# Gates in front, chunk products by halves, growth and within-chunk products inside the recurrence

### Which function is being tuned?

```python
q = _causal_conv_silu(h @ Wq, conv_q_w).reshape(b, t, H, Kd)
k = _causal_conv_silu(h @ Wk, conv_k_w).reshape(b, t, H, Kd)
v = _causal_conv_silu(h @ Wv, conv_v_w).reshape(b, t, H, Vd)
q = _l2norm(q) * Kd ** (-0.5)
k = _l2norm(k)
g = -jnp.exp(A_log) * jax.nn.softplus(h @ Wa + dt_bias)
beta = jax.nn.sigmoid(h @ Wb)
def step(S, inp):                      # scanned over the tokens
    q_t, k_t, v_t, g_t, b_t = inp
    S = S * jnp.exp(g_t)[..., None, None]
    kv = jnp.einsum('bhk,bhkv->bhv', k_t, S)
    delta = (v_t - kv) * b_t[..., None]
    S = S + k_t[..., :, None] * delta[..., None, :]
    o = jnp.einsum('bhk,bhkv->bhv', q_t, S)
    return (S, o)
gate = (h @ Wg).reshape(b, t, H, Vd)
o = _rmsnorm(o, o_norm_w) * jax.nn.silu(gate)
enc = o.reshape(b, t, VAL_DIM) @ Wo
x = x + enc
x_out = jax.nn.gelu(_layernorm(x) * ln2_g @ W2 + b2) + x
```

### What was edited?

- The gate projection (two matmuls of 128x256) moves from the recurrence to the front, beside the value projections, into the unused halves of their banks; the two SiLUs of the gates go with it, the first in the place of a one-element SiLU that loaded ScalarE's table.
- In the front the matmuls on zeros change from 14 + 4 + 3 + 4 of 128x512 in bf16 to 2 of 128x512, one of 128x384 and one of 128x256 in float32, and those ahead of the decay sums go.
- The squared norms of the keys go to bank 7, so that the products of keys and queries no longer wait until they are read; `k_len`, their root, is computed on GpSimd as soon as they are there, not between two products of the value side.
- VectorE builds nl as (kk x d_s) x constant instead of kk x (decay x constant x s), with one operation over all blocks fewer, and d_s ahead of it.
- The products of wk with the keys, the growth, p_t and q_eff are done by halves (one tile of 128 tokens each); the second half of the growth and both halves of the products within chunks stand between steps of the recurrence.
- The two products with W2 and the bias go from around the end of the recurrence to behind the output projection.

```diff
@@ -50,7 +50,7 @@
 
 SOFTPLUS = (5.50358094e-04, 10.13883097, 43.73341739, -6.16973863, 41.54714912)
 
-KEEP = {"first": 14, "h1": 4, "ms": 3, "decay": 4, "y": 10, "h": 36}
+KEEP = {"first": 2, "y": 10, "h": 36}
 JUNK = 256
 FRONT_JUNK = 512
 
@@ -112,6 +112,7 @@
         wo = late[:, WO_AT:WO_AT + HV // P * D].rearrange("p (c f) -> p c f", f=D)
         w2 = late[:, W2_AT:]
         idle = sb("idle", [P, FRONT_JUNK], BF16)
+        idle_wide = sb("idle_wide", [P, FRONT_JUNK])
         const = {name: cst[:, at] for name, at in CONST.items()}
         in4_past4 = cst[:, CONST["minus_in4"].start:CONST["past4"].stop]
         first = {name: first_sb[:, at] for name, at in FIRST.items()}
@@ -172,7 +173,7 @@
         def blocks(name):
             return sb(name, [P, NT, H, C])
 
-        a_diag, decay, decay_low, d_s = (blocks(n) for n in ("a_diag", "decay", "decay_low", "d_s"))
+        a_diag, decay, decay_low, d_s, m_up = (blocks(n) for n in ("a_diag", "decay", "decay_low", "d_s", "m_up"))
         n_low, n2_low, g_low, g2_low, g4_low, y2_up, u_inv = (
             blocks(n) for n in ("n_low", "n2_low", "g_low", "g2_low", "g4_low", "y2_up", "u_inv"))
 
@@ -181,8 +182,6 @@
             both = sb(name, [P, NT, H, 2 * C])
             return both, both[:, :, :, 0:C], both[:, :, :, C:]
 
-        decay_nl, _, _ = pair("decay_nl")
-        ds_nl, _, _ = pair("ds_nl")
         nl, n_up, l_up = pair("nl")
         me, m1_up, e_up = pair("me")
         gx, g_up, x4_up = pair("gx")
@@ -372,6 +371,8 @@
 
             pool.wait_ge(padded, CONV + 1)
             pool.wait_ge(const_in, 16)
+            pool.wait_ge(ssk_taken, 1)
+            power(col(k_len), col(n2k), plus_half[:, :]).then_inc(klen_ready, 1)
             pool.wait_ge(nl_ready, NT)
             pool.tensor_tensor(flat(e_up), flat(n_up), per_block(const["eye"]), ALU.add).then_inc(e_ready, 1)
 
@@ -388,8 +389,6 @@
             pool.wait_ge(gamma_ready, 1)
             pool.tensor_tensor(rhs[:, :, :, VD:].rearrange("p t h e -> p (t h) e"), flat(k_tok), spread(col(gamma), KD), ALU.mult)\
                 .then_inc(rhs_ready, 1)
-            pool.wait_ge(ssk_taken, 1)
-            power(col(k_len), col(n2k), plus_half[:, :]).then_inc(klen_ready, 1)
             pool.wait_ge(klen_ready, 1)
             for t in range(NT):
                 pool.wait_ge(vtok_ready, t + 1)
@@ -432,7 +431,7 @@
         @block.scalar
         def _(act):
 
-            act.wait_ge(idle_ready, 1)
+            act.wait_ge(idle_ready, 2)
             act.activation(spare[:, 0:1], idle[:, 0:1], ACT.Exp)
             act.wait_ge(first_in, 16)
             act.activation(nega[:, :], first["A_log"], ACT.Exp).then_inc(nega_ready, 1)
@@ -453,8 +452,13 @@
             act.activation(acc_q[:, :], bank[:, 7, 0:T], ACT.Identity, scale=taps(TAP_Q, CONV - 1)).then_inc(tap_ready, 1)
             act.wait_ge(g_ready, 1)
             act.activation(a_dec[:, :, :], g_log[:, :, :], ACT.Exp, scale=-1.0).then_inc(a_ready, 1)
-            act.activation(spare[:, 1:2], idle[:, 0:1], ACT.Silu)
-
+
+            def gate_of(t):
+                act.wait_ge(gates_mm, t + 1)
+                act.activation(gate[:, t, :, :], bank[:, 6 - t, T:T + HV].rearrange("p (h v) -> p h v", h=H), ACT.Silu).then_inc(gate_ready, 1)
+
+            act.wait_ge(v_mm, 1)
+            gate_of(0)
             act.wait_ge(k_conv, 1)
             act.activation(kq[:, 0, :], acc[:, :], ACT.Silu).then_inc(k_ready, 1)
             act.wait_ge(k_ready, 1)
@@ -469,10 +473,12 @@
                     act.activation(taps_v[:, f, i, lag:], src[:, 0:T - lag], ACT.Identity, scale=taps(TAP_V, f * CONV + i)).then_inc(taps_v_ready, 1)
 
             act.wait_ge(v_mm, 2)
+            act.wait_ge(gates_mm, NT)
             act.activation(v_raw[:, :], bank[:, 5, 0:T], ACT.Copy).then_inc(vraw_ready, 1)
             value_taps(0, bank[:, 6, 0:T], range(CONV))
             act.wait_ge(ktok_mm, 1)
             act.activation(k_tok[:, :, :, :].rearrange("p t h e -> p (t h e)"), bank[:, 4, 0:NT * P], ACT.Copy).then_inc(ktok_ready, 1)
+            gate_of(1)
             act.wait_ge(vraw_ready, 1)
             value_taps(1, v_raw, range(CONV))
             act.wait_ge(gamma_ready, 1)
@@ -493,24 +499,23 @@
                 act.wait_ge(wk_mm, t + 1)
                 act.activation(wk[:, t, :, :].rearrange("p h e -> p (h e)"), bank[:, 4 + t, 0:H * (VD + KD)], ACT.Copy).then_inc(wk_ready, 1)
             act.wait_ge(grow_mm, 1)
-            act.activation(grow[:, :, :].rearrange("p (t c) v -> p c t v", c=CT),
-                           bank[:, 4:8, 0:NT * VD].rearrange("p c (t v) -> p c t v", t=NT), ACT.Copy).then_inc(grow_ready, 1)
+            act.activation(grow[:, 0:CT, :], bank[:, 4:8, 0:VD], ACT.Copy).then_inc(grow_ready, 1)
 
             act.wait_ge(wxs_ready, 1)
             act.activation(w_abs[:, :], w_xs[:, :], ACT.Abs, scale=LIFT).then_inc(wabs_ready, 1)
-            for t in range(NT):
-                act.wait_ge(gates_mm, t + 1)
-                act.activation(gate[:, t, :, :], bank[:, 6 + t, 0:HV].rearrange("p (h v) -> p h v", h=H), ACT.Silu).then_inc(gate_ready, 1)
+            act.wait_ge(grow_mm, 2)
+            act.wait_ge(qeff_ready, NT)
+            act.activation(grow[:, CT:, :], bank[:, 0:CT, NT * 2 * C:NT * 2 * C + VD], ACT.Copy).then_inc(grow_ready, 1)
             act.activation(spare[:, 2:3], idle[:, 0:1], ACT.Gelu)
             act.wait_ge(o_mm, 1)
             act.activation(osq[:, 0:2, :, :], bank[:, 0:2, 0:NT * VD].rearrange("p h (t v) -> p h t v", t=NT), ACT.Square).then_inc(osq_half, 1)
             act.wait_ge(gated_half, 1)
             act.activation(osq[:, 2:4, :, :], bank[:, 2:4, 0:NT * VD].rearrange("p h (t v) -> p h t v", t=NT), ACT.Square).then_inc(osq_half, 1)
-            act.wait_ge(w2_mm, 1)
-            act.activation(w2c_cb[:, :, :].rearrange("p k f -> p (k f)"), bank[:, 7, 0:2 * D], ACT.Copy).then_inc(w2c_ready, 1)
             for k in (1, 0):
                 act.wait_ge(og_mm, 2 - k)
                 act.activation(ogT[:, k, :, :].rearrange("p t k -> p (t k)"), bank[:, 5 - k, 0:NT * P], ACT.Copy).then_inc(ogT_ready, 1)
+            act.wait_ge(w2_mm, 1)
+            act.activation(w2c_cb[:, :, :].rearrange("p k f -> p (k f)"), bank[:, 5, 0:2 * D], ACT.Copy).then_inc(w2c_ready, 1)
             for t in range(NT):
                 act.wait_ge(x1_mm, t + 1)
                 act.activation(x1T[:, t, :], bank[:, 2 + t, 0:P], ACT.Copy).then_inc(x1T_ready, 1)
@@ -562,12 +567,17 @@
                 for _ in range(n):
                     mm(bank[:, b, 512 - size:], idle[:, 0:P], idle[:, 0:size], start=True, stop=True)
 
-            pe.wait_ge(idle_ready, 1)
-            keep_warm(KEEP["first"], 3, FRONT_JUNK)
+            def keep_warm_wide(n, b, size):
+
+                for _ in range(n):
+                    mm(bank[:, b, 512 - size:], idle_wide[:, 0:P], idle_wide[:, 0:size], start=True, stop=True)
+
+            pe.wait_ge(idle_ready, 2)
+            keep_warm_wide(KEEP["first"], 3, FRONT_JUNK)
             pe.wait_ge(h1_ready, NT)
-            keep_warm(KEEP["h1"], 3, FRONT_JUNK)
+            keep_warm_wide(1, 3, 384)
             pe.wait_ge(ms_ready, 1)
-            keep_warm(KEEP["ms"], 3, FRONT_JUNK)
+            keep_warm_wide(1, 3, 256)
             pe.wait_ge(const_in, 16)
             for t in range(NT):
                 pe.wait_ge(hr_ready, t + 1)
@@ -588,26 +598,26 @@
             def values(f):
                 return mm(bank[:, 6 - f, 0:T], value_sb[:, f * P:(f + 1) * P], now, start=True, stop=True)
 
-            def gates(t, k):
-                of = slice(k * P, (k + 1) * P)
-                return mm(bank[:, 6 + t, of], now[:, t * P:(t + 1) * P], gate_in["g"][:, of], start=True, stop=True)
-
+            def gates(t):
+                return mm(bank[:, 6 - t, T:T + HV], now[:, t * P:(t + 1) * P], gate_in["g"], start=True, stop=True)
+
+            pe.wait_ge(gate_in_in, 16)
+            gates(0).then_inc(gates_mm, 1)
             pe.wait_ge(value_in, 16)
             values(0).then_inc(v_mm, 1)
             values(1).then_inc(v_mm, 1)
-
-            keep_warm(KEEP["decay"], 3, FRONT_JUNK)
+            gates(1).then_inc(gates_mm, 1)
             pe.wait_ge(e_ab_ready, 2)
             pe.wait_ge(adiag_ready, 1)
             mm(bank[:, 4, 0:NT * H * C], chunk_ones[:, :], a_diag[:, :, :, :].rearrange("p t h i -> p (t h i)"), start=True, stop=True)
             mm(bank[:, 4, NT * H * C:NT * H * C + NT * H], chunk_first[:, :], col(a_dec), start=True, stop=True).then_inc(a_mm, 1)
 
             pe.wait_ge(ksq_ready, 1)
+            pe.wait_ge(q_conv, 1)
             for i in range(NT):
-                last = mm(bank[:, 3, i * H:(i + 1) * H], ksq[:, 0, i * P:(i + 1) * P], const["head_sum"], start=True, stop=True)
+                last = mm(bank[:, 7, i * H:(i + 1) * H], ksq[:, 0, i * P:(i + 1) * P], const["head_sum"], start=True, stop=True)
             last.then_inc(ssk_mm, 1)
             pe.wait_ge(q_ready, 1)
```

(150 more changed lines are left out.)

### What did one profiled run look like?

How to read it: one execution, slowest core, us unless ns; L and a number is a source line. 1 busy time by engine, 2 the same in 40 slices (tenths; PEclk the granted TensorE clock), 3 DMA queues, 4 the chain that set the end, 5 groups by cost and what they waited for, 6 DMA issues and landing times.

```text
span 70.2 us, 2227 instructions; the slowest of 8 cores (68.5 to 70.2 us)
## 1 busy us (share of the span) xinstructions
PE 55.1 (79%) x928; PEld 39.2 (56%) x928; DVE 44.9 (64%) x170; ACT 27.9 (40%) x72; POOL 23.4 (33%) x36
## 2 busy tenths in 40 slices
PE   3999899457889987660999999992799669996460
PEld 1333484353777765540865896790496145883450
DVE  4258659998998999230023433997968833999430
ACT  5204046897812270320542541720329685150410
POOL 5040800000399999750005300299440062000000
PEclk9999999995556999997555555555558999999999
DMA  0949940000000000000000000000000000000002
GB/s 0 154 156 205 293 196 5 0 0 9 0 0 9 0 0 9 0 9 0 0 9 0 14 0 0 0 0 0 0 9 0 0 0 0 5 0 0 0 14 61
DMA packets 1306, 2.03 MB, mean 29 GB/s; under 512 B 144, under 2 KB 1168, under 8 KB 1296
## 3 DMA queue, kind: packets, MB, share of 16 engines
q1 hardware_dynamic: 1296, 1.89, 10.9%
HBM read 1.76 MB, written 0.13 MB: 27 GB/s over the span
## 4 chain that ended last, share of the span: by engine, by line
PE 32%; DVE 28%; POOL 14%; issue 9%; ACT 6%; DMA 6%; SPq 1%; DVEq 0%; POOLq 0%; ACTq 0%
DMA first_sb<-first 6%; PE bank L593 4%; POOL v_sum L380 4%; PE bank L767 3%; PE bank L691 3%; DVE x L1042 3%; PE bank L557 3%; PE bank L708 3%; POOL sc_klen L360 2%; PE bank L675 2%; PE bank L807 2%; POOL v_acc L382 2%; POOL rhs L396 2%; DVE acc L862 2%; DVE hh L1146 2%
## 5 line engine op out<-in xcount | busy, mean ns | idle before, releaser
L563 PE MATMUL bank<-idle 128*128 128x512 bf16 (+1 forms) x71 | 14.2, 359 | 1.2 <-DVE idle L815 1.2
L563 PEld LDWEIGHTS bank<-idle 128*128 128x128 bf16 x71 | 7.3, 105 | 7.1 <-issue 2.9
L1009 DVE TENSOR_TENSOR state<-grow,bank 128x64 f32<-128x64 f32 x6 | 1.3, 222 | 6.7 <-PE bank L691 6.7
L413 POOL TENSOR_TENSOR gw<-gate_act,gate_sb 128x256 f32<-128x256 f32 x2 | 1.8, 884 | 7.9 <-ACT gate_act L503 7.9
L360 POOL TENSOR_TENSOR f_o<-ms_o,minus_half 128x4 f32<-128x4 f32 x2 | 2.6, 1308 | 4.7 <-DVE ms_o L1028 4.7
L376 POOL TENSOR_TENSOR me<-nl,const_sb 128x256 f32<-128x256 f32 x1 | 0.7, 722 | 10.0 <-DVE nl L934 10.0
L360 POOL TENSOR_TENSOR r<-var,minus_half 128x2 f32<-128x2 f32 x2 | 1.4, 718 | 6.2 <-DVE var L1138 5.1
L593 PE MATMUL bank<-gate_sb,hT 128*128 128x128 f32 x8 | 3.2, 501 | 0.0
L675 PE MATMUL bank<-wk,ka 32*32 32x64 f32 x64 | 1.4, 270 | 2.2 <-issue 2.2
L557 PE MATMUL bank<-nl,n_low 32*32 32x64 f32 x64 | 2.1, 307 | 0.8 <-DVE n_low L937 0.8
L380 POOL TENSOR_TENSOR v_sum<-taps_v 128x512 f32<-128x512 f32 x2 | 2.7, 1356 | 0.0
(11 more groups left out here) (238 smaller groups left out, 152.1 us busy)
## 6 DMA issues: line engine op xcount, KB each, us to landing
late_sb<-late SPq DMA_DIRECT2D x1, 768.0 KB, 7.4
gate_sb<-gate SPq DMA_DIRECT2D x1, 224.0 KB, 6.0
ln_rows_sb<-ln_rows SPq DMA_DIRECT2D x1, 192.0 KB, 3.9
first_sb<-first SPq DMA_DIRECT2D x1, 151.0 KB, 4.3
const_sb<-const SPq DMA_DIRECT2D x1, 130.0 KB, 5.0
x_sb<-x SPq DMA_DIRECT2D x1, 128.0 KB, 2.6
value_sb<-value SPq DMA_DIRECT2D x1, 128.0 KB, 5.7
out<-out_sb SPq DMA_DIRECT2D x2, 64.0 KB, 1.6
```

The source lines that it names most:

```text
L563: mm(bank[:, b, 512 - size:], idle[:, 0:P], idle[:, 0:size], start=True, stop=True)
```

### How long did it take before?

| | |
|---|---|
| median of 3 runs | 72.53 us (72.15 to 73.0) |
| the profiled execution | 71.96 us |
| span of its slowest core (eight cores 68.5 to 70.2) | 70.2 us |
| busy: TensorE, VectorE, ScalarE, GpSimd | 79%, 64%, 40%, 33% |
| of TensorE's busy time: matmuls on zeros | 14.2 us of 55.1 |
| mean granted TensorE clock of that core | 0.805 |

### Faster or slower?

The edit saved 6.3% of the run time.

The kernel after took 68.28 us (median of 4 runs, 67.75 to 69.07) against 72.53 us; the ratio is 0.9369 with a 95% interval of 0.9281 to 0.9456. In all that follows, a ratio and its interval come from undisturbed runs alone, while the medians in us are of all runs, those with a slower die or core too.

A forecast was written before the change was run, and what follows sets the result against it. From 24 to 44 us TensorE and GpSimd were taken to alternate on the chain. Gains 0.5 + 1.2 + 1.4 + 0.4 = 3.5 us, less 0.4 us, gave 72.5 - 3.1 = 69.4 us, range 68.0 to 71.6.

The forecast's parts named there:

- The root of the key norms is hidden: Before the solve: the root's 1.61 us on GpSimd, done early, leaves the chain; solved values then need u_inv from VectorE.
- The front gives 0.5 us: Ahead of the solve: one 0.43 us operation off VectorE's path and key products not waiting for norms, counted 0.5 us.
- 0.4 us are lost again: In the front: waiting for the first gate's SiLU and the gate weights takes 0.4 us off the gain.
- The halves bring the first step forward: Recurrence start: first step no longer waits for all 64 growth matmuls and products within chunks; about 1.2 us gained.
- The steps give 1.4 us: Recurrence: four gate pieces leave, 2.9 us of TensorE; second growth, norms of q and one group enter; 1.4 us kept.
- the products with W2 0.4 us: End of the recurrence: products with W2 leave it, giving 0.4 us, as the output's norm on GpSimd then ends last.
- The pause without a releaser: Idle time of 2.18 us on the chain, taken to stay, a few instructions later.
- The other side: Front and inversion: fewer zeros drop the clock to 0.50, the pause comes twice, about 73.5 us; slower: 0.08.
- The forecast's other half: Inversion: granted clock stays down at 0.50 through it, so its matmuls on the path near double.

### Why was the prediction wrong in size?

The direction was right and so was the main reason, TensorE's work between the steps; two terms of the sum were too small, the front and, most of all, the steps with their end. The size was a third too small: 3.1 us were forecast and the ratio of 0.9369 (0.9281 to 0.9456) makes 4.6 us, 67.95 us against a range from 68.0.

The main cause of the gain is the recurrence, in which TensorE stood in line with work that no step needed. With the gates, the whole chunk products and the old end of the recurrence all put back, the kernel took 71.68 us, a ratio of 0.9883 (0.9824 to 0.9942), so these three make 3.7 us of the 4.6, give or take 0.8. One at a time the gates were worth 2.1 us (69.43 us with them back, ratio 0.9656) and the end 1.6 us (69.35 us, ratio 0.9588). The halves, undone alone, cost 1.0 us in the median of the cores' spans, from runs too far apart for an interval; with the gates back in the recurrence they cost hardly anything more (66.25 us in that median with both undone, 66.35 with the gates alone, where the kernel before took 69.1 and 69.4 beside them), so the gains overlap. On four cores that were at a granted clock of 0.50 from first to last state this stretch took 5.23 us, against 7.11 to 7.13 on the eight cores before, all at 0.50 too: this is work taken out of the line and no change of clock. What it would be worth at full clock isn't shown.

Step by step:

- *The root of the key norms is hidden, and u_inv then holds the solve.* Right. With the power put back in its late place the solve started 0.1 us later and the kernel took 67.78 us, no more than after.
- *The front gives 0.5 us, and 0.4 us are lost again to the gates' SiLU and weights: 0.1 us net.* This was a term that failed. The solve started at 26.26 us instead of 27.07, and with the recurrence put back as before the kernel was still 0.8 us faster (ratio 0.9883). The 0.4 us were not paid on the cores at full clock: TensorE had the gate products done and waited 1.1 us for VectorE's a_diag ahead of the decay sums, as in the kernel before. And the sum had nothing for the zeros. TensorE takes its work in order, and on three of the eight cores before, the zeros held the transposes of hr 0.3 to 0.7 us beyond the 0.43 us that they need behind hr; after, on none. With the old zeros put back into the kernel after, five cores were held, by up to 1.2 us, and the kernel took 68.55 us (ratio 0.9525) where one with as many matmuls but after's zeros took 67.72 (0.9383).
- *The halves bring the first step forward by 1.2 us.* About right: undone alone they cost 1.1 us from the solve to the first state, 1.0 us at the end. That they add to what the gates give was wrong, as said above.
- *The steps give 1.4 us and the products with W2 0.4 us.* This was the larger miss, 1.8 us forecast for what gave 2.6. The stretch from first to last state fell from 7.12 to 5.10 us, and the one from there to the first output product from 1.21 to 0.66: 2.6 us in all. The sum took the norms of q as a cost between earlier steps and gave nothing for the place that they left: they (0.94 us) and the products from the first four states (0.45 us) had stood between the fifth and sixth step, where TensorE was behind. At their new place the norms cost about 0.5 us, since a step without them waits for VectorE: on core 1 the step that holds them took 1.26 us, and 0.78 once they were put back at the end. Putting the old end back made the stretch 1.1 us longer and the one to the output 0.56.
- *The pause without a releaser stays at 2.18 us.* It stayed in kind and moved a few matmuls on, as said, but was 1.1 to 1.4 us, where before it was 1.4 to 2.5. What that gave can't be told from the halves, for the pause starts when TensorE has come to a place in its stream: with 13 small matmuls ahead it stood 13 earlier and lasted 1.4 to 1.9 us, and the time was the same (67.72 us, ratio 0.9383). In each of 24 core executions, before, after and with the 13 matmuls, it ended 2.2 to 2.7 us after a 16 KB transfer on an instruction queue had started. The Trainium skill, "Runtime: NRT & Kernel Launch", section "Instruction fetch mechanics", says that instructions are refilled in blocks of 16 KiB, 256 instructions, and that crossing a boundary is mostly hidden. The traces agree on the block's size. If the pause is such a refill, which its fixed place and its distance from the transfer make likely but no run proves, 1.1 to 2.5 us of it are not hidden here, in a stretch of hundreds of 32x32 matmuls; behind the next two transfers on the core of after that was read, among the steps, there was no such pause.
- *The other side: with fewer zeros the front's clock falls to 0.50 and the time rises to 73.5 us.* It came on single cores and in small. On most cores the granted clock of the front was as before. But core 0 of after, the slowest, had 0.50 from 9.7 to 13.1 us, and its timeline shows what that does (the first row is core 0, the second, in a fence of its own, core 1, both of after):

```profile
11.13 1.06 PE L602 MATMUL bank<-gate_sb,hT 128*128 128x256 f32 x2
```

```profile
10.29 0.59 PE L602 MATMUL bank<-gate_sb,hT 128*128 128x256 f32 x2
```

  With the gate products in the line, the decay sums came 0.45 us later than VectorE allowed. The forecast's other half, a slow inversion, came on this core too. Its second stretch at 0.50 ran from 19.9 to 26.8 us, where on the other seven it ended at 20.8 to 23.6, and from the first product of the inversion to the solve it took 10.65 us against 8.5 to 9.2 on the other seven, so that its solve started 2.3 us later than the median, of which 1.3 us were left at the first state. Over the eight profiled executions with after's float32 zeros, 6 of 64 core executions had value products of 0.63 us in the front instead of 0.38, and took 0.4 to 1.4 us longer from the first transpose to the decay sums; in two of them the granted clock had fallen to 0.50 there, in the other four no clock is on record ahead of 13.6 to 14.5 us. Of 16 with the old zeros none had such a front, which is too few to say that the zeros prevent it.

What took gain back is the spread of the cores. The median core won 5.3 us in the profiled executions, 4.75 over all runs, but the time is the slowest core's. The same core 0 had another 3.4 us at half clock from 54 to 57 us, in the feed-forward part, where a pair of its matmuls of 128x352 took up to 1.19 us on the chain instead of 0.82. From the first statistics of x1 to the end it took 19.7 us; core 5, with such a stretch too, took 19.8, and the other six 18.3. Why single cores get such stretches wasn't tried.

### What carries over to other kernels?

In a chain of small dependent steps, list everything that the in-order engine has between two steps, not only the largest pieces, and price each by whether its step was already filled; here the norms of q and 32 small products, back at the end of the line, cost the steps 1.1 us, half of what the gates cost the kernel. Gains of pieces that stand in the same line don't add up: try them together as well as alone. Matmuls on zeros ahead of a product that is due cost what they overrun by, which here differed from core to core; look at every core, as the slowest sets the time. Single cores at half clock in the front were seen only with the fewer zeros (6 of 64 against 0 of 16), a hint and no more. When a stretch of hundreds of tiny matmuls shows an idle time with no releaser, look for an instruction transfer ahead of it, and ask when it ends rather than how long it looks.

### What did the runs show of the hardware?

The kernel before had two kinds of core executions. Of the 216 timed alongside the experiments, six had a mean granted clock of 0.892 to 0.919 and took 63.1 to 63.6 us; the other 210 took 67.6 to 70.6 us at 0.874 or less, with nothing between. The kernel with gates, halves and end put back had three such among 80 (63.8 to 64.0 us at 0.92 to 0.947). None of these was profiled. The six are as fast as the fastest of 32 core executions of after (63.4 us), so one reading is that before, too, would be near 63 us where its long stretch at half clock from 33 us on stays away, and that the change pays by taking from that stretch work that costs nearly double there: the same pair of gate products took 1.06 us at 0.50 and 0.59 at full clock in the front of after. That reading is argued, not shown, and by it the gain would be far smaller on a core that keeps its full clock.
